# Two products of a graph network on one Trainium2 core: Wh and the output projection o swap their places in TensorE's order

## The chip, the cores and the metric

The kernel runs on one core of a Trainium2 chip. The core has a matrix engine (TensorE, PE in the profile), a vector engine (VectorE, DVE), a scalar engine (ScalarE, ACT), GpSimd (POOL) and SyncE (SP), which here issues every DMA. Each engine works through its own list of instructions in the order in which the program wrote it; semaphores tie the lists together. The metric is device time in microseconds for one launch. A profiled execution gives the trace; its span is the time from the first to the last instruction.

## The reference

128 graphs, each with 128 nodes of 512 features, go through two residual layers, each behind a layer norm and a relu:

```
h = relu(layernorm(x))
q, k, v = h Wq^T + bq, h Wk^T + bk, h Wv^T + bv          # 8 heads of 64
scores  = q k^T / 8 * (adj + adj)
ctx     = softmax(scores) v
x       = x + (ctx Wo^T + bo)                            # layer 0; ctx Wo^T is "o" below

h  = relu(layernorm(x))
Wh = h W                                                 # layer 1
e  = leaky_relu(Wh a1 + (Wh a2)^T, 0.2)
att = softmax over axis 1 of where(adj > 0.5, e, -9e15)
x  = x + elu(att Wh)
```

Products are made in float16 pairs: every factor is split in a high and a low part, and a product is hi x lo + lo x hi + hi x hi, summed in PSUM.

## The kernel before

One graph is one unit of work u, 128 rows by 512. The kernel is a software pipeline written out by hand: in slot t every engine does one step for each of several graphs, the later steps for the older graphs. There are 133 slots (t from -4 to 132); most of them are one loop of four. No scheduler has a say: the order of the work on an engine is the order of the code in its function `slot(t)`.

In slot t, TensorE (lines 514 to 616) does in this order: the first half of q or k for a later pair of graphs (`ps_qk_a`), the scores of graph t, the second half of q or k (`ps_qk_b`), v of graph t+2, ctx of graph t-1, **Wh of graph t-2**, **o of graph t-1**, the last product att x Wh of graph t-3 (`ps_ctx_hout`, called hout), and the edge sums of graph t-2 (`ps_v_edge`, lines 614 and 616, called edge). Wh and o are each one call of `split_product` (line 494): for each of four blocks of 128 rows a matmul of line 497 and one of line 498, then four of line 500, so 12 matmuls of 128x512. They write different PSUM banks (`ps_whh` and `ps_o`).

What each of the two waits for, and who waits for them:

- Wh needs h2T, the transposed input of layer 1, which SyncE fetches by a transposing DMA (line 358) once h2_parts is there. Its readers are ScalarE's wh_hi (line 702), then VectorE's two sums over Wh with the vector a, `times_a` (line 854, which the trace calls scrap<-ps_whh), then wh_lo (line 821). TensorE's edge needs wh1, the result of the first `times_a`.
- o needs ctxT_hi, which ScalarE makes out of ctx's PSUM (line 685), and ctxT_lo, which VectorE makes from both (line 821, called from line 920). Its reader is VectorE's x2 (line 957, x<-ps_o).

VectorE's list in slot t (lines 858 to 987) goes, among other things: leaky and its maximum, the mask and maximum of the scores, the low part of h1, qk_hi twice, **ctxT_lo**, the softmax of the edges, v_lo, **the first times_a (waits for wh_hi)**, **x2 (waits for o)**, the second times_a, the statistics of x2, wh_lo, the variance var_eps (line 835), exp_h (line 981), and shift (line 840, which waits for GpSimd's rstd, line 465). ScalarE's list (lines 647 to 731) goes: edge_relu, att, the first half of q or k, h1 and its high part, the second half of q or k, **ctxT_hi**, eight exponentials of the scores, v_hi, **wh_hi**, two halves of p_parts, exp_h and relu_h, h2 (line 724, which waits for shift), its high part. GpSimd's list has the two p_parts of line 458 (they wait for ScalarE's p_parts) ahead of rstd of line 465.

Of the kernel before, what the change touches and what calls it, by code (L numbers as in the profile page):

```python
# [38 lines left out]
def preln_gnn_two_layers(nc, x, adj, Wq, bq, Wk, bk, Wv, bv, Wo, bo, W1, a, out):  # L39
# [3 lines left out]
    C = E // P  # L43
# [8 lines left out]
    with ctx:  # L52
        def sb(name, shape, dt=F32):
            return ctx.enter_context(nc.sbuf_tensor(name, shape, dt))

        def bank(name, n=1):
            return ctx.enter_context(nc.psum_tensor(name, [P, n * 512], F32))

        def sem(name):
            return ctx.enter_context(nc.semaphore(name))  # L60
# [5 lines left out]
        wT_hi = {m: sb(f"w{m}T_hi", [P, C, E], F16) for m in MATRICES}  # L66
        wT_lo = {m: sb(f"w{m}T_lo", [P, C, E], F16) for m in MATRICES}
# [51 lines left out]
        h2T = sb("h2T", [P, 2, 2, C, S], F16)  # L119
# [20 lines left out]
        ps_wh = bank("ps_whh")  # L140
# [18 lines left out]
        w_lo_part = sem("w_lo_part")  # L159
# [53 lines left out]
        h2_turned = [sem(f"h2_turned{j}") for j in range(2)]  # L213
        wh_psum = sem("wh_psum")
        wh_hi_made = sem("wh_hi_made")
        wh_lo_made = sem("wh_lo_made")
# [50 lines left out]
        def has(u):  # L267
            return 0 <= u < B
# [208 lines left out]
        def _(pe):  # L477
            n = Counts(pe)
# [15 lines left out]
            def split_product(dst, a_hi, a_lo, b_hi, b_lo, blocks):  # L494

                for c in range(blocks):
                    pe.matmul(dst, a_hi(c), b_lo(c), start=(c == 0), stop=False)  # L497
                    pe.matmul(dst, a_lo(c), b_hi(c), start=False, stop=False)  # L498
                for c in range(blocks):
                    mm = pe.matmul(dst, a_hi(c), b_hi(c), start=False, stop=(c == blocks - 1))  # L500
                return mm
# [12 lines left out]
            def slot(t):  # L514
# [25 lines left out]
                u = t + 2  # L540
# [11 lines left out]
                u = t - 1  # L552
# [14 lines left out]
                if t == 1:  # L567
# [4 lines left out]
                        mm = pe.transpose(ps_o[:, c * P:(c + 1) * P], bo_v_col[:, c:c + 1].to_broadcast([P, P]),  # L572
                                          ident[:])
                    mm.then_inc(bo_turned, 1)
                u = t - 2
                if has(u):
                    pe.wait_ge(h2_turned[u % 2], n(16 * (u // 2 + 1), 32))
                    if u == 0:
                        pe.wait_ge(w_lo_part, 4 * C + 1)
                    else:  # L580
                        pe.wait_ge(wh_lo_made, n(u))
                    split_product(ps_wh[:], lambda c: h2T[:, u % 2, 0, c], lambda c: h2T[:, u % 2, 1, c],
                                  lambda c: wT_hi["1"][:, c], lambda c: wT_lo["1"][:, c], C).then_inc(wh_psum, 1)
                u = t - 1
                if has(u):
                    pe.wait_ge(ctx_lo_made, n(u + 1))
                    pe.wait_ge(ctx_hi_made, n(u + 1))
                    if u == 0:
                        pe.wait_ge(w_lo_part, 4 * C)
                        pe.wait_ge(bo_all_made, 1)  # L590
                    else:
                        pe.wait_ge(x2_made, n(u))
                    split_product(ps_o[:], lambda c: ctxT_hi[:, c], lambda c: ctxT_lo[:, c],
                                  lambda c: wT_hi["o"][:, c], lambda c: wT_lo["o"][:, c], C).then_inc(o_psum, 1)
                u = t - 3
                if has(u):
                    pe.wait_ge(att_lo_made, n(u + 1))
# [8 lines left out]
                u = t - 2  # L606
                if has(u):
# [8 lines left out]
                    pe.matmul(edge_ps, barred[:, u % TURNS], bar[:], start=False, stop=True).then_inc(edge_psum, 1)  # L616

            n.run(slot, before)

        @block.scalar  # L620
# [391 lines left out]
```

## Time and profile before

| what | value |
|---|---|
| median of 3 runs | 2348.52 us (2348.5 to 2348.58) |
| the profiled execution | 2350.69 us |
| its span | 2348.9 us |
| busy: TensorE, VectorE, ScalarE, GpSimd | 2060.3, 1812.4, 1601.3, 1422.0 us |
| granted TensorE clock, mean | 0.981 |
| granted clock from 300 to 2150 us | 1.00 |

A row of waits names the engine and line that stood still, who ended it, and then the total, the number of times and the longest. A row of the timeline gives start, duration, engine, line and operation with output<-input; a number in brackets is the time in which the engine stood still just before, and what ended it. Matmuls overlap: one of 128x512 is shown as 0.38 us long, and the next starts 0.22 us after it. The granted clock is 1.00 at TensorE's full 2.4 GHz and 0.50 at 1.2 GHz.

### The profile page before, as it was taken

To read this page: it belongs to the slowest core of one execution; us is meant where nothing else is said; L and a number is where in the kernel's file an instruction comes from. 1 tells how busy PE (TensorE), PEld (TensorE's weight loads), DVE (VectorE), ACT (ScalarE), POOL (GpSimd) and SP (SyncE) were. 2 spreads that over 40 slices of the span, in tenths; PEclk is the share of its full clock that TensorE was granted. 3 is DMA by queue.
4 is the path that set the end of the run, shared out by engine and by line. 5 is a ranking of instruction groups with operands and counts; after the bars stand their busy time and mean duration, and the time that the engine had idled before them with its cause. 6 is when DMAs were issued, how large, how long until landed. Compare 5 with 4: busy or idle time off the path is not lost.

```text
span 2348.9 us, 53256 instructions
## 1 busy us (share of the span) xinstructions
PE 2060.3 (88%) x16580; PEld 1316.6 (56%) x16580; DVE 1812.4 (77%) x4289; ACT 1601.3 (68%) x4370; POOL 1422.0 (61%) x1422
## 2 busy tenths in 40 slices
PE   4698989989999899898998998989989989899974
PEld 3455655555556555565565565655655556556541
DVE  4677788788787887877878878778788787887864
ACT  2466677676776776767777767677777676777763
POOL 0356666666666666665666666656666666566662
PEclk9799999999999999999999999999999999999996
DMA  4567666666666666667666666667666666666651
GB/s 144 129 146 149 154 155 156 150 160 152 154 161 155 144 160 156 152 153 162 150 156 153 159 148 161 153 152 160 155 145 158 157 152 154 160 153 153 146 113 45
DMA packets 676049, 350.77 MB, mean 149 GB/s; under 512 B 558256, under 2 KB 574640, under 8 KB 676016
## 3 DMA queue, kind: packets, MB, share of 16 engines
q1 hardware_dynamic: 676016, 350.36, 65.0%
q8 instruction: 17, 0.28, 0.0%
q14 instruction: 16, 0.13, 0.0%
HBM read 81.79 MB, written 33.55 MB: 49 GB/s over the span
## 4 chain that ended last, share of the span: by engine, by line
DVE 25%; issue 19%; POOL 17%; PE 17%; DMA 10%; ACT 8%; SPq 2%; DVEq 1%; POOLq 1%; ACTq 0%
DMA h2T<-h_parts 10%; POOL probs L453 4%; POOL p_parts L458 4%; ACT h L724 4%; PE ps_whh L497 3%; DVE h_parts L819 3%; POOL rstd L465 3%; PE ps_whh L498 3%; PE ps_whh L500 3%; PE ps_o L497 3%; PE ps_o L498 3%; PE ps_o L500 3%; DVE exp_h L981 2%; DVE wh_lo L821 2%; DVE x L957 2%
## 5 line engine op out<-in xcount | busy, mean ns | idle before, releaser
L425 POOL TENSOR_TENSOR qk_lo<-qk,qk_hi 128x512 f16<-128x512 f32 x256 | 306.5, 1216 | 347.6 <-DVE qk_hi L828 347.6
L690 ACT ACTIVATE probs<-probs,neg_max 128x128 f32<-128x128 f32 x1024 | 395.4, 396 | 3.1 <-DVE neg_max L903 3.1
L497 PE MATMUL ps_whh<-w1T_lo,h2T 128*128 128x512 f16 x512 | 199.6, 390 | 198.1 <-DMA h2T<-h_parts 198.1
L434 POOL TENSOR_TENSOR rstd<-var_eps,minus_half 128x1 f32<-128x1 f32 x128 | 70.5, 551 | 433.0 <-DVE var_eps L835 404.6
L458 POOL TENSOR_TENSOR p_parts<-probs,p_parts 128x512 f16<-128x512 f32 x256 | 292.4, 1163 | 1.7 <-ACT p_parts L710 1.7
L453 POOL TENSOR_TENSOR probs<-probs,row_inv_scaled 128x512 f32<-128x512 f32 x256 | 261.1, 1041 | 19.3 <-DVE row_inv_scaled L942 6.6
L710 ACT ACTIVATE p_parts<-probs 128x512 f16<-128x512 f32 x256 | 161.1, 630 | 152.3 <-POOL probs L453 152.3
L724 ACT ACTIVATE h<-x,shift,rstd 128x512 f32<-128x512 f32 x128 | 104.1, 813 | 233.6 <-DVE shift L840 233.6
L671 ACT ACTIVATE h<-x_norm,shift,rstd 128x512 f32<-128x512 f32 x128 | 104.2, 814 | 193.8 <-DVE shift L840 193.8
L864 DVE SCALAR_TENSOR_TENSOR leaky<-ps_v_edge,edge_relu 128x128 f32<-128x128 f32 x128 | 37.4, 292 | 234.0 <-ACT edge_relu L654 234.0
L840 DVE TENSOR_SCALAR shift<-mean_var,rstd 128x1 f32<-128x1 f32 x256 | 54.8, 214 | 192.9 <-POOL rstd L434 123.6
L854 DVE CUSTOM_DVE_ANT_0 scrap<-ps_whh,a_row,undo 128x512 f32<-128x512 f32 x256 | 189.2, 739 | 18.7 <-ACT wh_hi L702 18.7
L690 ACT ACTIVATION_READ_ACCUMULATOR probs<-probs,neg_max 128x1 f32 x1024 | 201.2, 196 | 0.0
L497 PEld LDWEIGHTS ps_whh<-w1T_lo,h2T 128*128 128x128 f16 x512 | 50.6, 99 | 265.9 <-DMA h2T<-h_parts 218.5
L497 PE MATMUL ps_o<-woT_lo,ctxT_hi 128*128 128x512 f16 x512 | 195.3, 381 | 4.5 <-DVE ctxT_lo L821 4.5
L498 PE MATMUL ps_whh<-w1T_hi,h2T 128*128 128x512 f16 x512 | 198.4, 387 | 0.0
L497 PE MATMUL ps_v_edge<-wvT_lo,h1T 128*128 128x512 f16 x512 | 193.7, 378 | 5.0 <-DVE v_lo L821 0.9
L498 PE MATMUL ps_o<-woT_hi,ctxT_lo 128*128 128x512 f16 x512 | 195.1, 381 | 0.0
L498 PE MATMUL ps_v_edge<-wvT_hi,h1T 128*128 128x512 f16 x512 | 193.8, 379 | 0.0
L898 DVE SCALAR_TENSOR_TENSOR probs<-ps_scores,undo,adj_sb 128x512 f32<-128x512 f32 x256 | 179.3, 742 | 0.0
L819 DVE TENSOR_TENSOR h_parts<-h,h_parts 128x512 f16<-128x512 f32 x256 | 173.6, 678 | 7.1 <-ACT h_parts L678 6.2
L472 POOL TENSOR_TENSOR y<-exp_h,relu_h 128x512 f32<-128x512 f32 x128 | 162.0, 1266 | 13.7 <-DVE exp_h L981 13.7
(159 smaller groups left out, 6576.4 us busy)
## 6 DMA issues: line engine op xcount, KB each, us to landing
x_norm<-in_x SPq DMA_DIRECT2D x128, 256.0 KB, 2.9
x_res<-in_x SPq DMA_DIRECT2D x128, 256.0 KB, 2.7
k_hi_hi<-qk_hi SPq DMA_DIRECT2D x256, 128.0 KB, 3.0
k_lo_lo<-qk_lo SPq DMA_DIRECT2D x256, 128.0 KB, 2.8
out<-y SPq DMA_DIRECT2D x128, 256.0 KB, 2.2
q_hi_lo<-qk_hi SPq DMA_DIRECT2D x128, 128.0 KB, 3.0
q_hi_lo<-qk_lo SPq DMA_DIRECT2D x128, 128.0 KB, 3.0
adj_sb<-in_adj SPq DMA_DIRECT2D x128, 64.0 KB, 1.8
```

The lines of the kernel that those rows point to most:

```text
L425: nc.gpsimd.tensor_tensor(qk_lo[:, t % 2, f0:f0 + 2], qk[:, f0:f0 + 2], qk_hi[:, t % 2, f0:f0 + 2], ALU.subtract).then_inc(done, 1)
L453: nc.gpsimd.tensor_tensor(probs[:, u % 2, heads], probs[:, u % 2, heads], row_inv_scaled[:, u % 2, heads].unsqueeze(2) .to_broadcast([P, H ...
L458: nc.gpsimd.tensor_tensor(p_parts[:, 1, heads], probs[:, u % 2, heads], p_parts[:, 0, heads], ALU.subtract).then_inc(p_lo_made, 1)
L472: nc.gpsimd.tensor_tensor(y[:, u % 2], exp_h[:], relu_h[:], ALU.add).then_inc(y_made, 1)
L497: pe.matmul(dst, a_hi(c), b_lo(c), start=(c == 0), stop=False)
L498: pe.matmul(dst, a_lo(c), b_hi(c), start=False, stop=False)
L690: ins = nc.scalar.activation(probs[:, u % 2, h], probs[:, u % 2, h], ACT.Exp, bias=neg_max[:, u % 2, h:h + 1], accum_out=row_sum[:, u % 2, ...
L710: nc.scalar.activation(p_parts[:, 0, heads], probs[:, u % 2, heads], ACT.Copy)\
L724: nc.scalar.activation(h2[:], x2[:, u % TURNS], ACT.Relu, bias=shift[:, 1:2], scale=rstd[:, 1:2]).then_inc(h2_made, 1)
L819: nc.vector.tensor_tensor(dst, src, hi, ALU.subtract).then_inc(done, 1)
L854: nc.vector.tensor_tensor_reduce(out=scrap[:], in0=ps_wh[:], in1=a_row[:, half], scale=(undo[:, 3:4], undo[:, 6:7])[half], scalar=0.0, op0 ...
L898: ins = nc.vector.scalar_tensor_tensor(out=probs[:, u % 2, j * 4:(j + 1) * 4], in0=ps_s[:, j * E:(j + 1) * E].rearrange("p (h s) -> p h s" ...
```

## The change

The block of Wh moves behind the block of o. All else stands as it was; VectorE, ScalarE, GpSimd and SyncE keep their lists.

```diff
--- before.py
+++ after.py
@@ -572,15 +572,6 @@
                     mm.then_inc(bo_turned, 1)
-                u = t - 2
-                if has(u):
-                    pe.wait_ge(h2_turned[u % 2], n(16 * (u // 2 + 1), 32))
-                    if u == 0:
-                        pe.wait_ge(w_lo_part, 4 * C + 1)
-                    else:
-                        pe.wait_ge(wh_lo_made, n(u))
-                    split_product(ps_wh[:], lambda c: h2T[:, u % 2, 0, c], lambda c: h2T[:, u % 2, 1, c],
-                                  lambda c: wT_hi["1"][:, c], lambda c: wT_lo["1"][:, c], C).then_inc(wh_psum, 1)
                 u = t - 1
                 if has(u):
                     pe.wait_ge(ctx_lo_made, n(u + 1))
@@ -592,6 +583,15 @@
                     split_product(ps_o[:], lambda c: ctxT_hi[:, c], lambda c: ctxT_lo[:, c],
                                   lambda c: wT_hi["o"][:, c], lambda c: wT_lo["o"][:, c], C).then_inc(o_psum, 1)
+                u = t - 2
+                if has(u):
+                    pe.wait_ge(h2_turned[u % 2], n(16 * (u // 2 + 1), 32))
+                    if u == 0:
+                        pe.wait_ge(w_lo_part, 4 * C + 1)
+                    else:
+                        pe.wait_ge(wh_lo_made, n(u))
+                    split_product(ps_wh[:], lambda c: h2T[:, u % 2, 0, c], lambda c: h2T[:, u % 2, 1, c],
+                                  lambda c: wT_hi["1"][:, c], lambda c: wT_lo["1"][:, c], C).then_inc(wh_psum, 1)
                 u = t - 3
```

TensorE's list before, from the last matmul of ctx to the edge of one slot (names as above; in brackets the semaphores that an instruction waits for):

```order
L500 MATMUL ps_ctx_hout<-pT,v_hi 64x128
L497 MATMUL ps_whh<-w1T_lo,h2T 128x512 [waits wh_lo_made,h2_turned1]
...
L500 MATMUL ps_whh<-w1T_hi,h2T 128x512 x4
L497 MATMUL ps_o<-woT_lo,ctxT_hi 128x512 [waits x2_made,ctx_hi_made,ctx_lo_made]
...
L500 MATMUL ps_o<-woT_hi,ctxT_hi 128x512 x4
L497 MATMUL ps_ctx_hout<-wh_lo,att_hi 128x512 [waits ctx_lo_made,ctx_hi_made,wh_lo_made,att_lo_made]
...
L614 MATMUL ps_v_edge<-ident,wh 128x128 [waits v_lo_made,wh1_made]
```

The same place on TensorE with the change:

```order
L500 MATMUL ps_ctx_hout<-pT,v_hi 64x128
L497 MATMUL ps_o<-woT_lo,ctxT_hi 128x512 [waits x2_made,ctx_hi_made,ctx_lo_made]
...
L500 MATMUL ps_o<-woT_hi,ctxT_hi 128x512 x4
L497 MATMUL ps_whh<-w1T_lo,h2T 128x512 [waits wh_lo_made,h2_turned1]
...
L500 MATMUL ps_whh<-w1T_hi,h2T 128x512 x4
L497 MATMUL ps_ctx_hout<-wh_lo,att_hi 128x512 [waits ctx_lo_made,ctx_hi_made,wh_lo_made,att_lo_made]
...
L614 MATMUL ps_v_edge<-ident,wh 128x128 [waits v_lo_made,wh1_made]
```

The 12 matmuls of o now stand right behind ctx, with the waits for ctxT_hi and ctxT_lo ahead of them, and the 12 of Wh between o and hout. VectorE's list at the place that reads both products is the same in both kernels:

```order
L821 SCALAR_TENSOR_TENSOR ctxT_lo<-ps_ctx_hout,ctxT_hi 128x512 [waits ctx_hi_made]
...
L821 SCALAR_TENSOR_TENSOR v_lo<-ps_v_edge,v_hi 128x512 [waits v_hi_made]
L854 ISA scrap,wh<-ps_whh,a_row,undo 128x512 [waits wh2_made,edge_psum,wh_hi_made]
L854 ISA wh 128x1
L957 SCALAR_TENSOR_TENSOR x<-ps_o,undo,x_res 128x512 [waits o_psum,x_plus_b]
L854 ISA scrap,wh<-ps_whh,a_row,undo 128x512 [waits wh1_made]
```

VectorE still reads Wh (its first times_a) ahead of o (its x2).

## Rows read from the trace of the kernel before

**Rows 1.** The waits of 300 to 2150 us: engine, line, releaser; us in total, times, longest.
```profile
DVE leaky L864 <- ACT edge_relu L654: 195.8, 106, 1.9
...
PE ps_whh L497 <- DMA h2T<-h_parts: 154.7, 106, 1.7
```

**Rows 2.** The timeline of TensorE in one slot: start us, us, engine, line, operation [idle before].
```profile
1200.85 0.23 PE L500 MATMUL ps_ctx_hout<-pT,v_hi 128*64 128x128 f16 x2
...
1202.61 0.39 PE L497 MATMUL ps_whh<-w1T_lo,h2T 128*128 128x512 f16 x1 [1.53 <-DMA h2T<-h_parts]
...
1205.21 0.38 PE L497 MATMUL ps_o<-woT_lo,ctxT_hi 128*128 128x512 f16 x1
...
1206.94 1.03 PE L500 MATMUL ps_o<-woT_hi,ctxT_hi 128*128 128x512 f16 x4
...
1209.01 0.28 PE L497 MATMUL ps_qk_a<-h1T,wqT_hi 128*128 128x256 f16 x1 [0.23 <-issue]
```

**Rows 3.** The timeline of VectorE in the same slot.
```profile
1204.02 0.68 DVE L821 SCALAR_TENSOR_TENSOR ctxT_lo<-ps_ctx_hout,ctxT_hi 128x512 f16<-128x512 f32 x1
...
1207.44 0.74 DVE L854 CUSTOM_DVE_ANT_0 scrap<-ps_whh,a_row,undo 128x512 f32<-128x512 f32 x1
...
1208.10 0.75 DVE L957 SCALAR_TENSOR_TENSOR x<-ps_o,undo,x_res 128x512 f32<-128x512 f32 x1
...
1210.97 0.15 DVE L835 TENSOR_SCALAR var_eps<-mean_var 128x1 f32<-128x1 f32 x1
...
1212.33 0.21 DVE L840 TENSOR_SCALAR shift<-mean_var,rstd 128x1 f32<-128x1 f32 x1 [0.52 <-POOL rstd L465]
```

**Rows 4.** The timeline of VectorE in the slot that follows.
```profile
1221.38 0.68 DVE L821 SCALAR_TENSOR_TENSOR ctxT_lo<-ps_ctx_hout,ctxT_hi 128x512 f16<-128x512 f32 x1
...
1224.99 0.73 DVE L854 CUSTOM_DVE_ANT_0 scrap<-ps_whh,a_row,undo 128x512 f32<-128x512 f32 x1
```

**Rows 5.** The timeline of slot 1, which has an o and no Wh.
```profile
105.83 0.68 DVE L821 SCALAR_TENSOR_TENSOR ctxT_lo<-ps_ctx_hout,ctxT_hi 128x512 f16<-128x512 f32 x1
...
106.56 0.61 PE L497 MATMUL ps_o<-woT_lo,ctxT_hi 128*128 128x512 f16 x1 [4.52 <-DVE ctxT_lo L821]
...
111.76 0.75 DVE L957 SCALAR_TENSOR_TENSOR x<-ps_o,undo,x_res 128x512 f32<-128x512 f32 x1 [4.19 <-PE ps_o L500]
```

**Rows 6.** The timeline of a late slot, in which ScalarE waits for Wh.
```profile
2282.36 0.60 ACT L702 ACTIVATE wh_hi<-ps_whh 128x512 f16<-128x512 f32 x1 [2.54 <-PE ps_whh L500]
...
2282.99 0.75 DVE L854 CUSTOM_DVE_ANT_0 scrap<-ps_whh,a_row,undo 128x512 f32<-128x512 f32 x1 [2.73 <-ACT wh_hi L702]
...
2283.55 2.27 POOL L458 TENSOR_TENSOR p_parts<-probs,p_parts 128x512 f16<-128x512 f32 x2 [1.18 <-ACT p_parts L710]
...
2287.88 0.15 DVE L835 TENSOR_SCALAR var_eps<-mean_var 128x1 f32<-128x1 f32 x1
...
2289.15 0.21 DVE L840 TENSOR_SCALAR shift<-mean_var,rstd 128x1 f32<-128x1 f32 x1 [0.52 <-POOL rstd L465]
```

**Rows 7.** The timeline of an early slot, in which Wh waits longer.
```profile
192.13 0.39 PE L497 MATMUL ps_whh<-w1T_lo,h2T 128*128 128x512 f16 x1 [2.24 <-DMA h2T<-h_parts]
...
197.07 0.75 DVE L854 CUSTOM_DVE_ANT_0 scrap<-ps_whh,a_row,undo 128x512 f32<-128x512 f32 x1 [0.75 <-ACT wh_hi L702]
...
199.27 0.75 DVE L957 SCALAR_TENSOR_TENSOR x<-ps_o,undo,x_res 128x512 f32<-128x512 f32 x1 [1.44 <-issue]
```

**Rows 8.** Windows of that stretch; the granted clock is the third figure from the end.
```profile
193.00:194.00 1.00, 1.00 (x4) 0.40 (x3) 0.93 (x4) 1.00 (x7) 1.00 (x2) 0.61 0.46 150
194.00:195.00 1.00, 1.00 (x4) 0.38 (x3) 0.97 (x2) 1.00 (x6) 1.00 (x1) 0.50 1.09 244
...
196.00:197.00 1.00, 1.00 (x4) 0.35 (x3) 0.32 (x1) 0.56 (x2) 1.00 (x2) 0.69 1.03 234
```

**Rows 9.** The timeline of TensorE in a late slot: its gap before ctx.
```profile
2290.20 0.33 PE L497 MATMUL ps_ctx_hout<-pT,v_hi 128*64 128x128 f16 x2 [3.58 <-DMA pT<-p_parts]
```

**Rows 10.** A window in that gap, its columns as in rows 8.
```profile
2288.00:2290.00 2.00, 0.00 (x0) 0.00 (x0) 0.85 (x3) 0.60 (x1) 1.89 (x2) 0.75 0.92 170
```

## The prediction

> **What bounds the kernel now.** I read the waits of the steady part first, then one slot engine by engine in the timeline, and last the windows with the granted clock. The steady part, 300 to 2150 us, has 106 slots [rows 1], so a slot takes 1850 / 106 = 17.45 us. In the waits the reader is to see two lines: TensorE stands before Wh in each slot until h2T has landed, 154.7 us or 1.46 us a slot, and VectorE stands before leaky, 1.85 us a slot [rows 1]. The first is the wait that the change goes for. It looks like the bound, but the timeline says otherwise. In the slot shown o ends at 1206.94 + 1.03 = 1207.97, and VectorE's x2 starts at 1208.10, 0.66 us behind the first times_a of 1207.44, with no wait of its own [rows 2, 3]. So TensorE delivers o just in time; what a slot takes is VectorE's list, which runs nearly without a gap from ctxT_lo through times_a, x2 and var_eps to shift [rows 3], and then goes by way of ScalarE's h2 and edge_relu to the next slot's leaky. That stretch is a ring: VectorE waits for what its own last step set off. A delay put into VectorE's list is not made good by a wait further on, since those waits move with it.
>
> **What the change moves.** It adds and removes no instruction; 24 matmuls change places. The wait before Wh goes: h2T is there when Wh first starts at 1202.61 [rows 2], and Wh will start later than that. What is late next is o's operand. Ctx ends at 1200.85 + 0.23 = 1201.08 [rows 2], but ctxT_lo runs on VectorE from 1204.02 to 1204.70 [rows 3], because it stands in its queue behind qk_hi, which no matmul of this swap makes earlier. Before, Wh filled that time; now TensorE stands 3.7 us instead of 1.5, and Wh stands queued behind o.
>
> Step by step for the slot shown, all from its own rows:
> - ctxT_lo to o: slot 1 has exactly the new order. There ctxT_lo ends at 105.83 + 0.68 = 106.51 and o starts at 106.56 [rows 5], so 0.05 us. New start of o: 1204.70 + 0.05 = 1204.75.
> - 24 matmuls: Wh's first to o's first is 1205.21 - 1202.61 = 2.60 us, o's first to its end 2.76 [rows 2]; together 5.36. Wh's end: 1210.11.
> - Wh to wh_hi to times_a: from the late slot, wh_hi starts at 2282.36 and times_a at 2282.99, so 0.63 us [rows 6]. For matmul end to wh_hi I take 0.03, the same handoff as from wh_hi's end at 2282.96 to times_a at 2282.99. New times_a: 1210.11 + 0.03 + 0.63 = 1210.77, against 1207.44 [rows 3]: 3.33 us later.
> - The slot that follows: ctxT_lo ends at 1222.06, times_a stands at 1224.99 [rows 4]; the new one is 1222.06 + 0.05 + 5.36 + 0.66 = 1228.13, 3.14 us later. The mean of the two is 3.24.
> - Behind times_a the list is as before: x2 finds o done (o's new end is about 1207.5), wh_lo and var_eps follow at their distances. GpSimd's p_parts come later too, since ScalarE makes its p_parts behind wh_hi: they start 1.19 us after wh_hi does and last 2.27 [rows 6], so they end 3.46 us after wh_hi's start; var_eps starts 0.63 + 3.53 = 4.16 us after it (1210.97 - 1207.44 = 3.53, rows 3). So rstd does not wait for GpSimd. With GpSimd idle, var_eps to shift takes 1.27 us [rows 6] against 1.36 [rows 3]: 0.1 us comes back.
> - Other covers: TensorE's edge needs wh1, so it waits after hout; it and the next qk_a then run about 3 us later than 1209.01 [rows 2], the same shift as VectorE's, so scores, v and ctx keep their lead. The DMAs are issued from results that shift alike.
>
> Sum without the clock: 3.24 - 0.1 = 3.14 us a slot. Wh and o stand together in slots 2 to 128; I count 124, and nothing for the last three, where the pipeline drains and x2 waits anyway. 124 x 3.14 = 389 us.
>
> **The clock.** In the steady part the waits before Wh are 1.7 us at the longest [rows 1], and the granted clock stays at 1.00 (the table). In one early slot the wait was 2.24 us; about 1.1 us after the matmuls resumed at 192.13 the clock fell to 0.50, which is 1.2 GHz, and it was back at full speed some 3.4 us later [rows 7, 8]. From Wh's first matmul to x2 it took 199.27 - 192.13 = 7.14 us there, against 5.36 + 0.03 at full clock: 1.75 us lost, and VectorE stood 0.75 + 1.44 us for it [rows 7]. In a late slot a gap of 3.58 us lowered the clock within the gap itself: the window 2288 to 2290 shows 0.75, and the matmuls start at 2290.20 [rows 9, 10]. The new gap of 3.7 us in every slot is longer than both. So I expect a fall in nearly each, either just behind the gap (cost 1.75 us, as o and Wh lie under it in full) or within it (less, as a part of the low stretch then passes with no matmuls). Ends: 0 if it never falls; 1.75 if it always falls behind the gap; and if both products run at 1.2 GHz throughout, twice the 2.4 us that o lost in slot 1 (111.76 - 106.56 = 5.20 against 2.79), 4.8 us. I take 1.5, near the row of the one early slot: 124 x 1.5 = 186 us.
>
> The Trainium skill (TensorE: Matmul & The Clock Gate, section "HAM oscillation — how this bites in real kernels") tells of a loop in which a wait for data in each round sends the clock down each time, so that every round's matmuls begin slow. The early slot agrees with it for one round; by the rule the steady slots would all pay, as summed here, and without it the sum would stay at the 389 us alone.
>
> The profiled execution took 2350.69 us, 2.2 over the median of 2348.52; the durations are its own, and the sum goes onto the median: 2348.5 + 389 + 186 = 2923 us.
>
> **Rivals.**
> - The clock doesn't fall, or in few slots only. For it: no steady slot shows a fall; against it: the 2.24 us gap. Time 2348.5 + 389 = 2738 us. Chance 0.20.
> - The clock stays low longer, since the gap comes again in each slot. For it: slot 1, where a whole o ran low after 4.52 us of standing still [rows 5]. One product low in each slot: 2738 + 124 x 2.4 = 3035 us; both: 2738 + 124 x 4.8 = 3333. Chance 0.13.
> - The delay is hidden: VectorE stands 1.85 us a slot before leaky [rows 1], and a later x2 could be taken from that; then the time would stay at 2348. Against it: that wait is the way from shift through ScalarE to edge_relu, and it starts only when shift is done. Chance 0.02.
> - Faster: the wait for h2T is the bound, and o fills it. Its place is TensorE behind ctx, its price the 1.46 us of each slot: 2348.5 - 124 x 1.46 = 2167 us. It decides from the point where ctxT_lo is done by 1202.61, where Wh starts now. It is done 2.1 us later. Chance 0.02.
>
> **How the numbers follow.** My forecast, a fall in nearly every slot, has 0.62; its own range is 1.0 to 1.9 us a slot for the clock, 2862 to 2974 us. The range for 8 in 10 takes in the case of the unchanged clock and reaches up to the case of one slow product: 2725 to 3030. Cases left over, 0.01, I count as slower. A change under 0.2%, or 5 us, could not be told from none here. Faster 0.02, same 0.02, slower 0.96.
>
> **What would show it.** Right: the line of TensorE before Wh goes from the waits, and one before o comes, ended by ctxT_lo, of 3.4 to 4 us a slot; ScalarE waits before wh_hi and VectorE before times_a, the latter some 3.2 us without the clock and 4.7 with it; TensorE waits before edge, ended by times_a, under 2 us; slots of 20.6 us at full clock, some 22 with falls; granted clock of the steady part near 0.92 (about 3.4 us at half speed of 22). Wrong: ctxT_lo well before o starts, an x2 that waits for o, a slot as long as before, or var_eps to shift grown because GpSimd is still at p_parts.

## The result, and the profile after

The changed kernel takes 2894.16 us (median of 4 runs, 2889.28 to 2904.8) against 2348.55: a ratio of 1.2329, 95% interval 1.2293 to 1.2364. It is slower by 546 us. The forecast was 2923 us, slower by 574; the range was 2725 to 3030.

The page of the kernel after first, its busy times, its slices of the granted clock and the shares of the chain that ended last:

```profile
span 2903.0 us, 53256 instructions
...
PE 2237.0 (77%) x16580; PEld 1345.3 (46%) x16580; DVE 1811.6 (62%) x4289; ACT 1588.5 (55%) x4370; POOL 1421.6 (49%) x1422
...
PEclk9889999999999999999999999999999999999996
...
DVE 28%; issue 27%; PE 24%; POOL 12%; ACT 7%; DMA 1%; POOLq 0%; DVEq 0%; SPq 0%; ACTq 0%
```

The same line of the kernel before, for the shares of the chain:

```profile
DVE 25%; issue 19%; POOL 17%; PE 17%; DMA 10%; ACT 8%; SPq 2%; DVEq 1%; POOLq 1%; ACTq 0%
```

VectorE, ScalarE and GpSimd are busy for the time that they were busy before: they do the same work. TensorE does too, but its busy time rose by 177 us, which is matmuls that run slower. In the chain that ended last, DMA fell from 10% to 1%: h2T has left it, as the change wanted.

The waits of the kernel after, from 300 to 2700 us (engine, line, releaser; us in total, times, longest):

```profile
ACT wh_hi L702 <- PE ps_whh L500: 510.4, 110, 5.1
DVE scrap L854 <- ACT wh_hi L702: 495.8, 110, 5.0
PE ps_o L497 <- DVE ctxT_lo L821: 397.1, 110, 3.7
POOL p_parts L458 <- ACT p_parts L710: 390.7, 110, 4.0
...
DVE leaky L864 <- ACT edge_relu L654: 201.4, 109, 1.9
...
PE ps_v_edge L614 <- DVE wh L854: 100.1, 110, 0.9
```

There are 110 slots in 2400 us, 21.8 us each, where there were 17.45. The line of TensorE before Wh [rows 1] is gone. In its place TensorE stands before o, 3.61 us a slot, until VectorE has made ctxT_lo, and VectorE stands before its first times_a, 4.51 us a slot. Its wait before leaky stays at 201.4 / 109 = 1.85 us a slot, as before [rows 1]: nothing of the new delay is taken from it.

One slot of VectorE after, to set beside rows 3 (start us, us, engine, line, operation, idle before):

```profile
1218.77 0.68 DVE L821 SCALAR_TENSOR_TENSOR ctxT_lo<-ps_ctx_hout,ctxT_hi 128x512 f16<-128x512 f32 x1
...
1227.22 0.75 DVE L854 CUSTOM_DVE_ANT_0 scrap<-ps_whh,a_row,undo 128x512 f32<-128x512 f32 x1 [4.94 <-ACT wh_hi L702]
...
1227.89 0.75 DVE L957 SCALAR_TENSOR_TENSOR x<-ps_o,undo,x_res 128x512 f32<-128x512 f32 x1
...
1230.76 0.15 DVE L835 TENSOR_SCALAR var_eps<-mean_var 128x1 f32<-128x1 f32 x1
...
1232.03 0.21 DVE L840 TENSOR_SCALAR shift<-mean_var,rstd 128x1 f32<-128x1 f32 x1 [0.52 <-POOL rstd L465]
```

From the start of ctxT_lo to times_a it took 1207.44 - 1204.02 = 3.42 us [rows 3]; now it takes 8.45. From times_a to var_eps it is 3.54 us as against 3.53, x2 still follows without a wait, and var_eps to shift is the 1.27 us of rows 6. TensorE in that slot, and the granted clock (third figure from the end) around it:

```profile
1219.51 0.39 PE L497 MATMUL ps_o<-woT_lo,ctxT_hi 128*128 128x512 f16 x1 [3.68 <-DVE ctxT_lo L821]
...
1228.11 0.32 PE L614 MATMUL ps_v_edge<-ident,wh 128*128 128x128 f32 x1 [0.91 <-DVE wh L854]
```

```profile
1216.00:1219.00 3.00, 0.00 (x0) 0.00 (x0) 2.97 (x6) 3.00 (x10) 0.32 (x1) 1.00 0.51 138
1219.00:1221.00 2.00, 1.49 (x7) 0.75 (x8) 1.90 (x5) 2.00 (x13) 2.00 (x2) 0.95 0.83 184
1221.00:1224.00 3.00, 3.00 (x9) 1.06 (x7) 1.24 (x4) 0.55 (x2) 2.51 (x4) 0.50 1.06 236
1224.00:1226.00 2.00, 2.00 (x11) 0.83 (x9) 0.00 (x0) 0.00 (x0) 0.00 (x0) 0.95 0.97 210
```

TensorE stands for three whole microseconds, begins o at full speed, is lowered to 1.2 GHz some 1.3 us later (0.95 over two microseconds is 0.2 us at half speed, the end of that window), and is back at 2.4 GHz 0.2 us into the window from 1224, 3.4 us after the fall. In the next slot the fall comes earlier:

```profile
1241.00:1242.00 1.00, 0.10 (x1) 0.11 (x2) 0.97 (x4) 1.00 (x7) 1.00 (x1) 0.64 0.57 33
```

TensorE is busy for only the last 0.10 us of this microsecond, as o starts at 1241.90, and the mean clock of 0.64 means 0.72 us at half speed; so the clock fell within the gap, some 0.6 us before o. Not every slot has a fall. Of the 110 waits before times_a in the timeline, 19 are 3.26 or 3.27 us and 91 lie between 4.5 and 5.0. One of the 19:

```profile
1204.94 0.75 DVE L854 CUSTOM_DVE_ANT_0 scrap<-ps_whh,a_row,undo 128x512 f32<-128x512 f32 x1 [3.27 <-ACT wh_hi L702]
```

The 91 average (495.8 - 19 x 3.27) / 91 = 4.77 us, so a fall costs 4.77 - 3.24 = 1.53 us where it comes; 3.24 is the wait without a fall, as e1_fill below has it. The trace has 46 falls within the gap, with waits of 4.50 to 4.72 us, and 45 behind the start of o, with 4.84 to 4.97: the prediction named both cases, and expected the first to cost less.

### The profile page after: what moved, and what is told of

The parts are those of the page before. It is cut to its first block, busy times and chain, and to the rows that moved or that the text cites. A ratio compares the mean times of both kernels' runs of the same rounds, so it can differ in the third digit from the quotient of the medians.

```text
span 2903.0 us, 53256 instructions
## 1 busy us (share of the span) xinstructions
PE 2237.0 (77%) x16580; PEld 1345.3 (46%) x16580; DVE 1811.6 (62%) x4289; ACT 1588.5 (55%) x4370; POOL 1421.6 (49%) x1422
## 4 chain that ended last, share of the span: by engine, by line
DVE 28%; issue 27%; PE 24%; POOL 12%; ACT 7%; DMA 1%; POOLq 0%; DVEq 0%; SPq 0%; ACTq 0%
PE ps_o L497 5%; PE ps_o L498 4%; DVE probs L898 4%; PE ps_o L500 4%; PE ps_whh L497 3%; PE ps_whh L498 3%; DVE qk_hi L828 3%; PE ps_whh L500 3%; POOL y L472 3%; DVE ctxT_lo L821 3%; POOL rstd L434 2%; DVE wh_lo L821 2%; POOL probs L453 2%; DVE x L957 2%; DVE h_parts L819 2%
## 5 line engine op out<-in xcount | busy, mean ns | idle before, releaser
L497 PE MATMUL ps_o<-woT_lo,ctxT_hi 128*128 128x512 f16 x512 | 256.4, 501 | 451.9 <-DVE ctxT_lo L821 451.9
L702 ACT ACTIVATE wh_hi<-ps_whh 128x512 f16<-128x512 f32 x128 | 76.4, 597 | 598.4 <-PE ps_whh L500 598.4
L497 PEld LDWEIGHTS ps_o<-woT_lo,ctxT_hi 128*128 128x128 f16 x512 | 58.9, 115 | 544.0 <-DVE ctxT_lo L821 369.4
L434 POOL TENSOR_TENSOR rstd<-var_eps,minus_half 128x1 f32<-128x1 f32 x128 | 70.5, 551 | 433.7 <-DVE var_eps L835 404.8
L498 PE MATMUL ps_o<-woT_hi,ctxT_lo 128*128 128x512 f16 x512 | 253.2, 495 | 0.0
L497 PE MATMUL ps_whh<-w1T_lo,h2T 128*128 128x512 f16 x512 | 209.0, 408 | 10.0 <-DMA h2T<-h_parts 10.0
L498 PE MATMUL ps_whh<-w1T_hi,h2T 128*128 128x512 f16 x512 | 204.7, 400 | 0.0
L465 POOL TENSOR_TENSOR rstd<-var_eps,minus_half 128x1 f32<-128x1 f32 x128 | 115.8, 904 | 131.8 <-DVE var_eps L835 131.8
L500 PE MATMUL ps_o<-woT_hi,ctxT_hi 128*128 128x512 f16 x512 | 178.1, 484 | 0.0
```

The lines of the kernel that those rows point to most:

```text
L434: nc.gpsimd.tensor_tensor(rstd[:, 0:1], var_eps[:, 0:1], minus_half[:], ALU.pow).then_inc(rstd1, 1)
```

## The experiments

My theory had three parts that add up: the 24 matmuls may start only when ctxT_lo is done; VectorE reads Wh, now the later product, ahead of o; and the longer gap lowers the clock. The rivals were that one of them is the whole loss, that the clock has no part in it, and that the wait for h2T had been the bound.

**e1_fill: no gap, so no fall of the clock.** Extra matmuls on constant weights go into the bank of Wh between ctx and o; Wh then overwrites them.

```diff
+FILL = 15
...
+                u = t - 2
+                if has(u) and u >= 1 and has(t - 1):
+                    pe.wait_ge(wh_lo_made, n(u))
+                    for i in range(FILL):
+                        pe.matmul(ps_wh[:], wT_hi["v"][:, i % C, 0:P], wT_hi["v"][:, i % C], start=True, stop=True)
                 u = t - 1
                 if has(u):
                     pe.wait_ge(ctx_lo_made, n(u + 1))
```

> The changed kernel with 15 extra matmuls of 128x512 on constant weights between ctx and o, written to the bank of Wh, which Wh then overwrites. They last 15 x 0.2165 = 3.25 us and so fit into the gap of 3.4 to 3.7 us; nothing that others wait for is changed. Theory (the gap lowers the clock, and the lower clock is a part of the loss by itself): granted clock 1.00 in the steady part, VectorE's wait before times_a falls from a mean of 4.51 us to 3.2, and the time is that of the sum without the clock, 2348.5 + 389 = 2738 us, give or take 15. Rival (the 1.3 us above the sum have another cause, such as slower handoffs or contention): the time stays near 2894 us, whatever the clock does.

Measured: 2752.56 us, ratio 1.1713 (1.1694 to 1.1733). Its clock in the steady part (a window, the third figure from the end) and its wait before times_a (300 to 2250 us):

```profile
300.00:2150.00 1850.00, 1736.48 (x12902) 1024.94 (x12899) 1247.03 (x2963) 1102.76 (x3056) 992.33 (x987) 1.00 0.57 130
```

```profile
DVE scrap L860 <- ACT wh_hi L708: 304.7, 94, 3.3
```

The clock stays at 1.00, and the wait is 304.7 / 94 = 3.24 us, the figure of the sum. The extra matmuls do not hold o up: in this trace o starts 0.06 or 0.13 us after ctxT_lo, as in the kernel after. So the falls of the clock cost 2894.2 - 2752.6 = 142 us of the 546, and more work on TensorE made the kernel faster. By the medians that is 142 / 124 = 1.15 us a slot, by the trace of the kernel after 4.51 - 3.24 = 1.27; that execution, of 2904.8 us, was the slowest of its four. The time lies 15 us over the sum without the clock, at the edge of what was expected. Most of that is in the size of one term: over 90 steady slots (graphs 20 to 109) it takes 6.78 us from the start of ctxT_lo to times_a in e1_fill and 3.46 in the kernel before, 3.32 us more and not 3.24, and 124 x 0.08 = 10 us.

**e2_wait: the late start alone.** The kernel before, Wh ahead of o, and Wh made to wait for ctxT_lo too.

```diff
                     pe.wait_ge(h2_turned[u % 2], n(16 * (u // 2 + 1), 32))
+                    if has(t - 1):
+                        pe.wait_ge(ctx_lo_made, n(t))
```

> The kernel before, Wh still ahead of o, with one wait more: Wh also waits for ctxT_lo, as o does. Theory (what counts is when the 24 matmuls may start, and then which product VectorE reads first): Wh ends 2.76 us and o 5.36 us after 1204.75, so times_a comes 0.73 us later and x2 2.04 us later than before (0.54 and 1.85 in the other slot); the slot grows by x2's delay, 1.95 less 0.1. Without the clock 2348.5 + 124 x 1.85 = 2578 us; the gap is as long as in the changed kernel, so the clock falls too, some 1.27 us a slot as there, and the time is about 2735 us (2578 to 2790). Rival (the order in which VectorE reads is everything, the late start is hidden): 2349 us. Rival (the late start is everything): as the changed kernel, 2894 us.

Measured: 2825.18 us, ratio 1.2023 (1.2003 to 1.2043). Both rivals fall, 2349 and 2894, but it is 90 us above my figure and outside my range. VectorE in one of its slots, and the clock there:

```profile
1206.96 0.68 DVE L823 SCALAR_TENSOR_TENSOR ctxT_lo<-ps_ctx_hout,ctxT_hi 128x512 f16<-128x512 f32 x1
...
1213.69 0.75 DVE L856 CUSTOM_DVE_ANT_0 scrap<-ps_whh,a_row,undo 128x512 f32<-128x512 f32 x1 [3.05 <-ACT wh_hi L704]
...
1216.20 0.75 DVE L959 SCALAR_TENSOR_TENSOR x<-ps_o,undo,x_res 128x512 f32<-128x512 f32 x1 [1.75 <-PE ps_o L500]
```

```profile
1204.00:1206.00 2.00, 0.00 (x0) 0.00 (x0) 1.97 (x3) 1.89 (x5) 0.13 (x1) 1.00 0.83 220
1206.00:1208.00 2.00, 0.26 (x1) 0.14 (x2) 1.87 (x6) 2.00 (x11) 1.13 (x1) 0.71 0.24 18
1208.00:1212.00 4.00, 4.00 (x11) 1.41 (x10) 2.47 (x5) 1.81 (x9) 3.47 (x5) 0.50 1.04 250
1212.00:1214.00 2.00, 2.00 (x7) 0.77 (x6) 0.31 (x1) 0.94 (x2) 0.16 (x1) 0.58 0.02 5
```

As meant, x2 now waits for o, and not times_a alone for Wh. The clock fell within the gap here and stayed low for 6.8 us, over the whole of Wh, twice as long as in the slot of the kernel after. This slot's long wait of x2 comes in 23 of 91 slots, each fourth. That left open whether the clock is all of the 90 us.

**e5_wait_fill: the same with the gap filled** (e2_wait with the block of e1_fill ahead of Wh, FILL = 14).

> e2_wait (Wh ahead of o, Wh also waiting for ctxT_lo) with 14 extra matmuls on constant weights in its gap, as in e1_fill. Open was whether e2_wait's surplus, 2825 us against the 2735 expected, is the clock (its steady part shows 0.90, and some slots show it low for 6.8 us) or a delay that the sum missed. Theory (the clock): granted clock 1.00, and the time is the sum without the clock, 2348.5 + 124 x 1.85 = 2578 us, up to 2600, as e1_fill came out 14 us above its own sum. Rival (a missed delay): above 2680 us at full clock.

Measured: 2593.87 us, ratio 1.1038 (1.1019 to 1.1056), granted clock 1.00. The surplus of e2_wait was mostly the clock: it cost 2825.2 - 2593.9 = 231 us, 1.9 a slot, where 124 x 1.27 = 157 was expected. The other 16 of the 90 us lie in the sum without the clock, 2593.9 against 2578. At full clock the late start costs 2593.9 - 2348.5 = 245 us, and the order in which the products are read 2752.6 - 2593.9 = 159 us more.

**e3_x2first: VectorE's list turned to the new order.** The changed kernel, with x2 and its statistics ahead of both times_a.

```diff
-                if has(t - 2):
-                    dve.wait_ge(wh_hi_made, n(t - 1))
-                    times_a(t - 2, 0)
                 u = t - 1
                 if has(u):
                     dve.wait_ge(x_plus_b, n(u + 1))
...
-                if has(t - 2):
-                    times_a(t - 2, 1)
                 u = t - 1
                 if has(u):
                     dve.wait_ge(x2_made, n(u + 1))
                     nc.vector.bn_stats(stats[:, 1], x2[:, u % TURNS]).then_inc(stats2, 1)
+                if has(t - 2):
+                    dve.wait_ge(wh_hi_made, n(t - 1))
+                    times_a(t - 2, 0)
+                    times_a(t - 2, 1)
```

> The changed kernel with VectorE's list turned to the new order: x2 and its statistics stand ahead of both times_a. Theory (the loss is in part that VectorE waits for Wh with x2 queued behind): x2 and the statistics, 0.67 + 0.69 us, run in the wait, the wait before times_a falls from 4.51 to about 3.15 us, and each slot loses 1.35 us: 2894 - 124 x 1.35 = 2727 us, give or take 40 for the clock, whose falls may lie otherwise. Rival (x2 comes when o is done, and where times_a stands costs nothing): 2894 us. Rival (the swap is good once its reader follows it): below 2349 us.

Measured: 2732.44 us, ratio 1.1636 (1.1617 to 1.1655): the expected figure, but the next run shows that two errors of the expectation cancelled, so the hit was luck.

**e7_x2_fill: e3_x2first with the gap filled** (FILL = 11).

> e3_x2first (changed order on TensorE, x2 and its statistics ahead of times_a on VectorE) with 11 extra matmuls on constant weights in the gap before o. Theory (three parts add up: late start, reading order, clock): the reading order is worth 1.35 us a slot at full clock too, so 2752.5 - 124 x 1.35 = 2585 us (2570 to 2610), granted clock 1.00. What is left above 2348.5, some 237 us or 1.9 a slot, is the late start of the 24 matmuls, as in e5_wait_fill. Rival (the clock's falls in e3_x2first cost nothing, as its clock of 0.96 is higher): 2732 us.

Measured: 2633.59 us, ratio 1.1213 (1.1194 to 1.1232), clock 1.00; 49 us above the figure and outside its range. Turning VectorE's list is worth 2752.6 - 2633.6 = 119 us or 0.96 a slot, not 1.35, and less than the 159 us that the other way of reading the first product first, e5_wait_fill, is below e1_fill. VectorE, and then GpSimd, in one slot of it:

```profile
1210.41 0.75 DVE L860 CUSTOM_DVE_ANT_0 scrap<-ps_whh,a_row,undo 128x512 f32<-128x512 f32 x1 [1.57 <-ACT wh_hi L708]
...
1211.20 0.75 DVE L860 CUSTOM_DVE_ANT_0 scrap<-ps_whh,a_row,undo 128x512 f32<-128x512 f32 x1
...
1212.68 0.15 DVE L841 TENSOR_SCALAR var_eps<-mean_var 128x1 f32<-128x1 f32 x1
1212.76 1.03 DVE L986 SCALAR_TENSOR_TENSOR exp_h<-exp_h,x 128x512 f32<-128x512 f32 x1
1214.40 0.21 DVE L846 TENSOR_SCALAR shift<-mean_var,rstd 128x1 f32<-128x1 f32 x1 [0.61 <-POOL rstd L466]
```

```profile
1210.97 2.27 POOL L459 TENSOR_TENSOR p_parts<-probs,p_parts 128x512 f16<-128x512 f32 x2 [2.19 <-ACT p_parts L716]
1213.20 1.00 POOL L466 TENSOR_TENSOR rstd<-var_eps,minus_half 128x1 f32<-128x1 f32 x1
```

Two things were left out. The second times_a needs the first one's result and follows it by 0.79 us, where x2 used to stand between them, so var_eps comes 2.27 us after the first times_a and not 3.54: a gain of 1.27, not 1.35. And var_eps is now done at 1212.83 while GpSimd is at p_parts until 1213.24; exp_h takes 1.03 us beside it instead of 0.68, and var_eps to shift grows from 1.27 to 1.72 us here (1.64 against 1.29 in the mean of the 90 slots). It is the bound that the prediction had set aside for the changed kernel (p_parts end 3.46 us after wh_hi's start, var_eps comes at 4.16): with 1.27 us less it binds. In e3_x2first the clock cost 2732.4 - 2633.6 = 99 us, less than the 142 taken over, and that hid it.

**e4_early: the ring of VectorE made shorter.** The kernel before, with the statistics of x_norm, the mask barred and the variance of layer 0 moved ahead of leaky.

```diff
             def slot(t):
+                u = t + 4
+                ...
+                    nc.vector.bn_stats(stats[:, 0], x_norm[:, u % TURNS]).then_inc(stats1, 1)
+                ...
+                    nc.vector.tensor_scalar(barred[:, u % TURNS], adj_sb[:, u % TURNS], 0.5, None, ALU.is_le)\
+                ...
+                    variance(u, 0, aggr1, var1)
                 u = t - 3
                 if has(u):
                     dve.wait_ge(edge_relu_made, n(u + 1))
...
```

Their old places behind leaky, cut here, are empty.

> The kernel before with four of VectorE's instructions moved: the statistics of x_norm, the bar mask and the variance of layer 0 stand ahead of leaky, in the time in which VectorE waits for edge_relu. Theory (VectorE's list and its own latencies are the ring that sets the slot, the wait for h2T does not): 0.6 + 0.13 + 0.21 + 0.1 us of work go into a wait of 1.85 us, and the wait for rstd of layer 0, 0.76 us, is hidden, so up to 1.8 us a slot go; TensorE's own work of 16.0 us a slot then is the next bound, so 1.3 to 1.45 us of it show: 2349 - 124 x 1.4 = 2175 us (2160 to 2230). Rival (TensorE's wait for h2T is the bound): h2T comes at most 0.6 us earlier, as h2's low part does, 2275 us. Rival (the waits only change places): 2349 us.

Measured: 2319.43 us, ratio 0.9865 (0.9842 to 0.9887): 29 us and not 175; nearer to the rival of moved waits than to mine. Its waits from 300 to 2150 us:

```profile
PE ps_whh L497 <- DMA h2T<-h_parts: 149.9, 109, 1.6
...
DVE x L957 <- issue: 91.2, 81, 1.3
...
DVE leaky L879 <- ACT edge_relu L654: 48.7, 81, 0.7
...
DVE x L957 <- PE ps_o L500: 19.0, 27, 0.9
```

The wait before leaky shrank as meant, but x2 now waits for o, (91.2 + 19.0) / 108 = 1.02 us a slot, and TensorE for h2T as before. The chain of waits shows why (start, us, what):

```profile
1220.43 3.08 DMA h2T<-h_parts
1223.50 0.05 issue
1223.55 0.39 PE ps_whh L497
...
1226.32 0.22 PE ps_o L497
```

It goes from h2T through Wh and o to x2, and on through shift, h2, edge_relu and leaky to the low part of h2, which stands behind leaky in VectorE's list, and so to the next h2T: a second ring, nearly as long as the first.

The move should have shortened this ring too, as the statistics of x_norm no longer stand between leaky and the low part of h2. But the low part itself became longer. In the kernel before, on VectorE:

```profile
1215.50 0.68 DVE L819 TENSOR_TENSOR h_parts<-h,h_parts 128x512 f16<-128x512 f32 x1
```

In e4_early, on VectorE and then on GpSimd:

```profile
1218.61 1.20 DVE L819 TENSOR_TENSOR h_parts<-h,h_parts 128x512 f16<-128x512 f32 x1
```

```profile
1217.99 1.27 POOL L440 TENSOR_TENSOR x_res<-x_res,bo_all 128x512 f32<-128x512 f32 x1
```

It now runs beside GpSimd's x_res, which in the kernel before started at 1217.27, after it had ended. In 81 of 108 slots it takes 1.2 to 1.4 us. So part of the missing gain is this collision; how much was not measured by a run of its own.

**e6_ring: the second ring made shorter too.** e4_early, with the low part of h2, which the DMA of h2T waits for, also ahead of leaky.

```diff
+                u = t - 2
+                if has(u):
+                    dve.wait_ge(h2_hi_made, n(u + 1))
+                    split_low(h2_parts[:, u % 2, 1], h2[:], h2_parts[:, u % 2, 0], h2_lo_made)
                 u = t - 3
                 if has(u):
                     dve.wait_ge(edge_relu_made, n(u + 1))
...
-                u = t - 2
-                if has(u):
-                    dve.wait_ge(h2_hi_made, n(u + 1))
-                    split_low(h2_parts[:, u % 2, 1], h2[:], h2_parts[:, u % 2, 0], h2_lo_made)
```

> e4_early with one more move on VectorE: the low part of h2 stands ahead of leaky. Open was why e4_early gave 29 us and not 175. Theory (a second ring of nearly the same length runs through h2T: shift, h2, its low part, the DMA of h2T, Wh, o, x2, and bound as soon as the first was shortened): the low part then comes 1.3 us earlier in a slot, h2T too, TensorE's wait before Wh nearly goes, x2 waits less for o, and the slot falls from 17.2 to about 16 us, TensorE's own work: 2319 - 124 x 1.2 = 2170 us (2160 to 2240). Rival (TensorE's other stalls or GpSimd bind at once): 2300 us or more. Rival (the moves only shift work about): 2319 us.

Measured: 2215.38 us, ratio 0.9430 (0.9414 to 0.9446): 134 us faster than the kernel before and the best of all here. Its steady part:

```profile
300.00:2150.00 1850.00, 1806.12 (x14560) 1134.81 (x14557) 1601.76 (x3725) 1388.22 (x3855) 1279.37 (x1244) 1.00 0.71 163
```

TensorE is busy for 1806 of 1850 us: with both rings shortened the matmuls themselves are what is left. The low part of h2 is also clear of GpSimd again (0.7 us in all but 3 of the 224 instructions of line 819), so this run does not separate the shorter ring from the end of the collision.

## Why the prediction was right, and where it was off

- **What is late next.** Right: o's operand. TensorE stands 3.61 us a slot before o, 3.4 to 4 was forecast, ended by ctxT_lo; before edge it stands 0.91, under 2 was forecast.
- **The sum without the clock.** The way from ctxT_lo over 24 matmuls to times_a is what e1_fill has, 3.32 us a slot more than before where 3.24 was taken from two slots; the 0.1 us that comes back at shift was there (1.29 us against 1.39 in the mean). The total came out at 404 us there (2752.6 - 2348.5) and not 389; the step was right, its total 4% low.
- **No relief from other waits.** Right: the wait before leaky kept its 1.85 us, x2 found o done, var_eps to shift took 1.27 us, and GpSimd was not in the way.
- **The clock.** The mechanism was right and the size of a fall too, 1.53 us against 1.5. The step that was off is "in nearly each slot": 91 of 110 have one, and the term came to 142 us (e1_fill) where 186 stood. The mean granted clock from 300 to 2700 us was 0.94, where 0.92 was forecast. The rule of the Trainium skill named there (TensorE: Matmul & The Clock Gate, section "HAM oscillation — how this bites in real kernels"), that a wait in each round sends the clock down in each, agrees with 91 of the 110 rounds here, 83%.
- **The total.** The sum without the clock was 15 us low and the clock 44 us high; the two errors partly cancel, so that the total of 574 us against 546 is nearer than the term of the clock alone.
- **What bounds the kernel before.** Here the reading fell short. VectorE's list was taken for the one ring and the wait for h2T for something beside it. That was enough for this change, which lengthens VectorE's ring, but e4_early showed a second ring through h2T, Wh, o and x2 that binds once 0.3 us a slot are gone (17.10 us a slot against 17.39, means of the 90 slots). The remark that o comes just in time [rows 2, 3] was its trace, 0.13 us between the end of o and x2, and it was not followed to the end. The page of the kernel before had it too, in the lines of the chain that ended last:

```profile
DMA h2T<-h_parts 10%; POOL probs L453 4%; POOL p_parts L458 4%; ACT h L724 4%; PE ps_whh L497 3%; DVE h_parts L819 3%; POOL rstd L465 3%; PE ps_whh L498 3%; PE ps_whh L500 3%; PE ps_o L497 3%; PE ps_o L498 3%; PE ps_o L500 3%; DVE exp_h L981 2%; DVE wh_lo L821 2%; DVE x L957 2%
```

The transfer of h2T has 10% there, and Wh and o 9% each. So the wait for h2T was nearly as much of a bound as VectorE's list; which of the two leads, no run separates, since none shortens the way through h2T alone. Only the swap is no way to shorten it, as it sets o behind ctxT_lo and Wh behind o.

By runs the loss splits into late start 245 us (e5_wait_fill over the kernel before), reading order 159 (e1_fill over e5_wait_fill) and clock 142 (the kernel after over e1_fill). That these make 546 us is no test, since each is the step from one run to the next; what the runs show is the size of each.

## What to carry to other kernels

Before two pieces of work are swapped because the first one waits, look up in the timeline when the second one's operands are ready, and who reads the results in which order: here the operand came 2.1 us after the wait that was to go had ended, and VectorE's list still read the moved product first. In a loop of engines that wait for each other, look for every ring and its length, not only for the one whose waits are largest; a wait is worth its removal only if no other ring is within that distance. Before work is moved into a wait, look up what the other engines do in that time: the same instruction took 0.68 us in its old place and 1.20 beside GpSimd. When a change lets TensorE stand longer than it did, price the clock from a stretch of the trace with a gap of that length.

## What the runs showed of the hardware that was not expected

- With 15 more matmuls a slot on TensorE the kernel was faster by 142 us, and with 14 more by 231 us in the pair e2_wait and e5_wait_fill: the granted clock stayed at 1.00, and the added work stood in a gap.
- Two kernels with gaps of nearly the same length (3.61 us a slot in the kernel after, 3.70 in e2_wait: 337.0 / 91) paid unequally for the clock, 1.15 and 1.87 us a slot. In e2_wait each fourth slot has the clock low for 6.8 us, over the whole of Wh; in the kernel after 19 of 110 slots have no fall at all. What decides it was not settled.
- exp_h, two inputs of 128x512 on VectorE, took 0.68 us where GpSimd had ended p_parts before it (e1_fill) and 1.03 us where p_parts was still running (e7_x2_fill). The low part of h2 took 0.68 us before and 1.20 beside GpSimd's x_res (e4_early).
